# A transformer layer on eight cores: softmax sums in column groups, and the first loads two at a time

**Trace summary.** How to read it: one execution, slowest core, us unless ns; L and a number is a source line. 1 busy time by engine, 2 the same in 40 slices (tenths; PEclk the granted TensorE clock), 3 DMA queues, 4 the chain that set the end, 5 groups by cost and what they waited for, 6 DMA issues and landing times.

```text
span 1828.3 us, 22539 instructions; the slowest of 8 cores (1825.9 to 1828.3 us)
## 1 busy us (share of the span) xinstructions
PE 1798.1 (98%) x8448; PEld 814.5 (45%) x8448; DVE 711.5 (39%) x841; ACT 536.4 (29%) x539; POOL 143.4 (8%) x252
## 2 busy tenths in 40 slices
PE   6999999999999999999999999999999999999997
PEld 2444444444444444434444444444444444444444
DVE  5436777777666666688620000000000030210315
ACT  0135556555555555672211111111110000000001
POOL 3001000000000011010000000000000000000011
PEclk9999999999999999999999999999999999999999
DMA  9934323223253324375876544545544485565776
GB/s 162 161 71 76 61 56 67 55 56 61 59 99 60 53 38 62 57 115 152 230 165 112 81 73 77 79 73 80 75 75 70 75 161 88 95 106 76 156 128 177
DMA packets 70889, 172.45 MB, mean 94 GB/s; under 512 B 22912, under 2 KB 22912, under 8 KB 68480
## 3 DMA queue, kind: packets, MB, share of 16 engines
q0 software_dynamic: 29952, 109.07, 39.4%
q1 hardware_dynamic: 39680, 59.85, 12.6%
q10 hardware_dynamic: 1152, 2.10, 0.5%
HBM read 248.58 MB, written 27.26 MB: 151 GB/s over the span
## 4 chain that ended last, share of the span: by engine, by line
PE 97%; DMA 1%; ACT 1%; DVE 0%; issue 0%; DVEq 0%; POOL 0%; ACTq 0%; POOLq 0%
PE ps L784 24%; PE ps L755 23%; PE ps L469 12%; PE ps L460 12%; PE ps L464 6%; PE ps L607 6%; PE ps L658 6%; PE ps L725 5%; PE ps L744 2%; PE ps L627 1%; PE ps L617 1%; DMA W<-wvc 1%; ACT X L874 0%; PE ps L800 0%; DVE X L1042 0%
## 5 line engine op out<-in xcount | busy, mean ns | idle before, releaser
L755 PE MATMUL ps<-X,W 128*128 128x512 bf16 x1920 | 414.6, 379 | 0.0
L784 PE MATMUL ps<-W,H 128*128 128x512 bf16 x1904 | 412.1, 379 | 0.0
L874 ACT ACTIVATE X<-ps,neg_b 128x1024 bf16<-128x1024 f32 x256 | 284.5, 1112 | 242.1 <-PE ps L658 232.6
L1042 DVE TENSOR_TENSOR X<-X 128x1024 f32<-128x1024 f32 x224 | 274.4, 1225 | 180.1 <-ACT X L874 169.9
L755 PEld LDWEIGHTS ps<-X,W 128*128 128x128 bf16 x1920 | 187.8, 98 | 226.6
L784 PEld LDWEIGHTS ps<-W,H 128*128 128x128 bf16 x1904 | 186.3, 98 | 224.6
L1121 DVE TENSOR_TENSOR X<-ps,bo_bc 128x512 f32<-128x512 f32 x24 | 16.6, 691 | 662.0 <-PE ps L784 660.3
L469 PE MATMUL ps<-W,H 128*128 128x512 bf16 x768 | 188.9, 382 | 15.3 <-DMA W<-wvc 15.3
L917 ACT ACTIVATE H<-ps,b_sb 128x1024 bf16<-128x1024 f32 x64 | 71.3, 1114 | 353.1 <-PE ps L755 347.6
L607 PE MATMUL ps<-X,H 128*128 128x512 bf16 x512 | 152.2, 379 | 2.0 <-ACT X L874 1.7
L658 PE MATMUL ps<-X 128*128 128x512 bf16 x480 | 142.7, 379 | 0.5 <-DVE nprod L986 0.4
(11 more groups left out here) (119 smaller groups left out, 1081.4 us busy)
## 6 DMA issues: line engine op xcount, KB each, us to landing
W<-p1t POOLq DMA_DIRECT2D x62, 512.0 KB, 5.9
W<-p2n POOLq DMA_DIRECT2D x60, 512.0 KB, 8.5
H<-xtc POOLq DMA_DIRECT2D x16, 512.0 KB, 50.7
W<-wqt POOLq DMA_DIRECT2D x16, 512.0 KB, 7.8
xpieces<-xn SPq DMA_DIRECT2D x32, 256.0 KB, 3.9
xbo_scr<-xpieces SPq DMA_DIRECT2D x32, 256.0 KB, 4.3
H<-xbo_scr SPq DMA_DIRECT2D x8, 1024.0 KB, 7.1
x_scr<-H SPq DMA_DIRECT2D x8, 1024.0 KB, 4.9
```

Source lines behind the costliest of these rows:

```text
L755: ins = t.matmul(bank[b0 + c], wslab[ring(ho)][:, half(i, 128)], X[:, i * 1024 + c * 512:i * 1024 + (c + 1) * 512], start=(i == 0), stop=( ...
L784: ins = t.matmul(bank[s], hid[k][:, half(s, 128)], w[:, half(i, 512)], start=(k == 0), stop=(k == (31 if p == 3 and s == 7 else 63)))
L874: a.activation(out=pbuf[n % 3], in_=pair[turn(h, tc) % 2], func=AF.Exp, bias=neg_b[:, h:h + 1]).then_inc(a_exp, 1)
L1042: v.tensor_add(acc, acc, pbuf[n % 3]).then_inc(d_acc, 1)
```

**Starting point.**

| what | before |
|---|---|
| time, median of 3 runs | 1830.33 us (1829.89 to 1830.41) |
| time of the profiled execution | 1830.17 us |
| its span on the slowest core | 1828.3 us |
| TensorE busy | 1798.1 us (98%) |
| VectorE busy | 711.5 us (39%) |
| ScalarE busy | 536.4 us (29%) |
| GpSimd busy | 143.4 us (8%) |
| share of the chain of waits on TensorE | 97% |

**Reference program.**

```python
q = (x @ Wq.T + bq) * cos(rot)          # per head, 128 wide
k = (x @ Wk.T + bk) * sin(rot)
v = x @ Wv.T + bv
scores = q @ k.T / sqrt(128) * spiral_weight[head]
attn = softmax(scores)                  # over the 2048 keys
x = layernorm(x + (attn @ v) @ Wo.T + bo)
h = gelu(x @ proj1.T + proj1_bias)
x = layernorm(x + h @ proj2.T + proj2_bias)
```

**Change tried.** The sums of heads 0 to 12 are computed in four column groups: group c holds in its 32 partitions the sums of 256 of the 1024 rows, from eight matmuls with 32 columns of ones. ScalarE copies 128x256 in place of 128x1024, and VectorE takes one reciprocal of 128x256 in place of four. GpSimd's queue then stores one partition of each group to DRAM (4x256) and loads the 1024 values back into every partition of `rec`. The multiplication waits for that, and moves from step 7 to step 11 of the next head. At the start, the queue issues the third to sixth piece only as earlier ones land, so that two are on the way at a time; the biases of V are loaded after the first Wv piece has landed; and TensorE runs six matmuls whose result nobody reads between the landing of the first x piece and the wait for the first Wv piece. The statistics of the layer norms share memory with the new tile `rec4`.

```diff
     consts = nc.dram_tensor("consts", [128, 68], F32, kind="ExternalInput").ap()
     xbo_scr = nc.dram_tensor("xbo_scr", [1024, 2048], F32, kind="Internal").ap()
     x1_scr = nc.dram_tensor("x1_scr", [1024, 2048], F32, kind="Internal").ap()
+    rec_scr = nc.dram_tensor("rec_scr", [4, 256], F32, kind="Internal").ap()
     r2_scr = nc.dram_tensor("r2_scr", [1024, 512], F32, kind="Internal").ap()
     out = nc.dram_tensor("out", [1024, 2048], F32, kind="ExternalOutput").ap()
...
         b2_bc = sbuf("b2_bc", [128, 2048], F32)
         bo_bc = sbuf("bo_bc", [128, 2048], F32)
-        ln_st = [sbuf(f"ln_st{i}", [128, 24 if i < 7 else 30], F32) for i in range(8)]
+        rec4 = sbuf("rec4", [128, 256], F32)
+        ln_st = [rec4[:, i * 24:i * 24 + (24 if i < 7 else 30)] for i in range(8)]
         ln_mv = [sbuf(f"ln_mv{i}", [128, 2], F32) for i in range(8)]
         ln_cols = sbuf("ln_cols", [128, 24], F32)
         ln_sd, ln_rs, ln_nm = [[ln_cols[:, k * 8 + i:k * 8 + i + 1] for i in range(8)]
...
         s_bo = sem("s_bo")
         s_bv = [sem("s_bv0"), sem("s_bv1")]
         s_b2 = sem("s_b2")
+        s_rst, s_rec = sem("s_rst"), sem("s_rec")
         s_xt = [sem(f"s_xt{i}") for i in range(8)]
         s_x = [sem(f"s_x{i}") for i in range(16)]
         s_xp = [sem("s_xp0"), sem("s_xp1")]
...
         d_trig, d_const, d_v = sem("d_trig"), sem("d_const"), sem("d_v")
         d_nsel, d_nprod = sem("d_nsel"), sem("d_nprod")
         d_acc, d_hl, d_norm = sem("d_acc"), sem("d_hl"), sem("d_norm")
+        d_rec = sem("d_rec")
         d_xbo, d_r1 = sem("d_xbo"), sem("d_r1")
         d_mv1, d_x1bf = sem("d_mv1"), sem("d_x1bf")
         d_r2, d_mv2, d_nm2 = sem("d_r2"), sem("d_mv2"), sem("d_nm2")
...
                             in_=bvr[:, half(c, 512)].to_broadcast([128, 512]),
                             ).then_inc(s_bv[c % 2], 16)
+            e.wait_ge(s_wv[0], 16)
             load_bv(0)
             load_bv(1)
             e.wait_ge(d_v, 18)
...
                 e.dma_start(out=dst, in_=src, max_dma_last_dim=8192).then_inc(done, 16)
             for g in range(4):
+                if g == 1:
+                    e.wait_ge(s_x[4], 16)
                 load(H[:, half(g, 2048)], xtc[g], s_x[g])
+                if g == 1:
+                    e.wait_ge(s_wv1[0], 16)
                 load(wslab[2 + g], wvc[g], s_wv[g])
+                if g == 0:
+                    e.wait_ge(s_x[0], 16)
                 load(H[:, half(4 + g, 2048)], xtc[4 + g], s_x[4 + g])
+                if g == 0:
+                    e.wait_ge(s_wv[0], 16)
                 load(wv1[g], wvc[4 + g], s_wv1[g])
             load(wk[0], wkt[0], s_wk[0])
             load(wslab[1], wqt[0], s_wq)
...
                 load(H[:, half(i, 2048)], xtc[i], s_x[i])
             load(wk[1], wkt[1], s_wk[1])
             for h in range(16):
+                if 2 <= h < 15:
+                    e.wait_ge(d_rec, h - 1)
+                    e.dma_start(out=rec_scr[:], in_=rec4[0:128:32, :]).then_inc(s_rst, 16)
+                    e.wait_ge(s_rst, 16 * (h - 1))
+                    e.dma_start(out=rec, in_=rec_scr.rearrange("a b -> (a b)").unsqueeze(0)
+                                .to_broadcast([128, 1024])).then_inc(s_rec, 16)
                 if h < 15:
                     if h < 14:
                         e.wait_ge(pe_k, 4 * (h + 1))
...
+            t.wait_ge(s_x[0], 16)
+            for _ in range(6):
+                t.matmul(bank[7], H[:, half(0, 128)], H[:, half(0, 512)], start=True, stop=True)
             for g in range(4):
                 for a in range(16):
                     c, blk = V_SEQ[a]
...
             def denom(h, dst):
                 t.wait_ge(d_hl, h + 1)
+                if h < 13:
+                    for part in range(2):
+                        for c in range(4):
+                            ins = t.matmul(dst[32 * c:32 * c + 32, 0:256], ones_sq_sb[:, 0:32],
+                                           hl[:, half(4 * part + c, 256)],
+                                           start=(part == 0), stop=(part == 1))
+                    ins.then_inc(pe_den, 1)
+                    return
                 for sc in range(2):
                     for part in range(2):
                         ins = t.matmul(dst[:, half(sc, 512)], ones_sq_sb[:],
...
             def denom_out(h, src):
                 a.wait_ge(pe_den, h + 1)
-                a.activation(out=rec if h < 15 else rec15, in_=src, func=AF.Copy).then_inc(a_den, 1)
+                if h < 13:
+                    a.activation(out=rec4[:], in_=src[:, 0:256], func=AF.Copy).then_inc(a_den, 1)
+                else:
+                    a.activation(out=rec if h < 15 else rec15, in_=src,
+                                 func=AF.Copy).then_inc(a_den, 1)
             a.wait_ge(d_v, 16)
...
             def normalise(h):
                 v.wait_ge(a_av, h + 1)
+                if h < 13:
+                    v.wait_ge(s_rec, 16 * (h + 1))
                 v.drain()
                 v.tensor_mul(pool_a[h], avraw if h < 15 else avraw15,
                              rec if h < 15 else rec15).then_inc(d_norm, 1)
...
                         v.wait_ge(a_exp, n + 1)
                         v.drain()
                         v.tensor_add(acc, acc, pbuf[n % 3]).then_inc(d_acc, 1)
-                    if 0 < h < 15 and 3 <= tc <= 6:
-                        recip(h - 1, tc - 3)
-                    if 0 < h < 15 and tc == 7:
+                    if 0 < h < 14 and tc == 3:
+                        v.wait_ge(a_den, h)
+                        v.reciprocal(rec4[:], rec4[:]).then_inc(d_rec, 1)
+                    if h == 14 and 3 <= tc <= 6:
+                        recip(13, tc - 3)
+                    if 0 < h < 15 and tc == (11 if h < 14 else 7):
                         normalise(h - 1)
                     if 0 < h < 12 and tc in (1, 8, 10) and (h, tc) != (11, 10):
                         if h == 1 and tc == 1:
...
                         if s == 0:
                             v.wait_ge(s_r2r, 128)
                         v.drain()
-                        v.bn_aggr(ln_mv[s][:], ln_st[s][:]).then_inc(d_mv2, 1)
+                        v.bn_aggr(ln_mv[s][:], ln_st[s]).then_inc(d_mv2, 1)
                         v.wait_ge(a_sd2, s + 1)
                         v.reciprocal(ln_rs[s][:], ln_sd[s][:])
                         v.drain()
```

**Predicted.** The prediction took TensorE, 98% busy, to bound the kernel. From 1830.3 us it subtracted 5 for the sums and 2.5 for the start, giving about 1822.8 us, range 1817.5 to 1828.0.

**Outcome.** About level: a run takes 0.21% less time than it did.

| what | before | after |
|---|---|---|
| time, median of 13 runs each | 1830.2 us | 1826.78 us |
| ratio, 95% interval | | 0.9979 (0.997 to 0.9988) |
| time of the profiled execution | 1830.17 us | 1825.84 us |
| its span on the slowest core | 1828.3 us | 1824.3 us |
| TensorE busy | 1798.1 us | 1787.1 us |

The kernel became faster by about 3.8 us by the ratio (0.0021 of 1830 us). In some runs the cores of a die show a lower clock and a longer time; such runs and cores are left out of all ratios and readings, but not of the medians.

The account below looks back on a forecast made before the run.

Parts of the forecast that it names:

- the sum: The forecast's arithmetic for the whole kernel: 1830.3 - 5 (sums of 13 heads) - 2.5 (start), about 1822.8 us.
- TensorE sets the end: Whole kernel: TensorE is 98% busy and the chain of waits lies 97% on it, so TensorE time removed counts.
- The price of a sum on TensorE, 0.86 us against 0.42 to 0.5: One head's sums on TensorE: 0.86 us before, about 0.42 or 0.5 after; 0.4 us in each of 13 heads, 5 us.
- The work on VectorE lies off the path: In the heads: ScalarE's shorter copy and VectorE's reciprocal, a quarter of the columns, lie off the path.
- The way through DRAM fits: Step 3 to step 11 of a head: two small transfers, 4 to 10 us each, should fit in some 22 us.
- the strongest way to a slower kernel: Spread sums land after step 11, VectorE stops, 13 heads grow about 1 us each: about 1843 us; slower had chance 0.04.
- The start, 5 us earlier with 2 to 3 us given back: Kernel start: first matmul at about 10.5 us in place of 15.30, 2 to 3 us given back, net 2.5 us.
- The giving back: At the start: next pieces issued late for the fifth and ninth column of work, and slow biases, return 2 to 3 us.

**Why the prediction was half right.**

The forecast was 7.5 us less, 5 from the sums and 2.5 from the start; about 3.8 us less was measured (ratio 0.9979, interval 0.997 to 0.9988). The main cause of the gain is the sums: with the sums changed and the old start, the ratio was 0.998, and in the changed kernel the stretch of the heads is shorter by 3.80 to 3.85 us on each of the eight cores. The start gave nothing: the heads begin 0.03 us earlier in the mean of the cores, and 0.69 us later in a second profile of the same start. So the measured time lies inside the stated range of 1817.5 to 1828.0 us only because that range was wide: one of the two gains is missing, and the other is short by a wait that the sum did not have.

**TensorE sets the end.** Right. What the heads no longer take of TensorE comes off the time: 3.8 us in the heads and 3.8 us by the ratio, at the end of 1800 us of work.

**The price of a sum on TensorE, 0.86 us against 0.42 to 0.5.** Right. A head gains 0.42 us wherever nothing else is in the way. The forecast of 5 us in 13 heads was, if anything, low: with the multiplication by the reciprocals in step 9 of a head in place of step 11, all 13 heads gain it, 5.53 us together. The Trainium skill, in "TensorE: Matmul & The Clock Gate", Part 3, Packing small matmuls, says that matmuls on different column groups of the array overlap, and gives 2.38 times for three groups of 512 columns. The trace agrees: four matmuls of 512 columns in four groups start at 238.68 us in the kernel before and the next work at 238.91, 0.23 us, where four full ones took 0.86 us.

**The work on VectorE lies off the path.** Here the first step failed. The forecast took the move of the multiplication from step 7 to step 11 for free, since VectorE is busy 39% of the time, and asked only whether the transfers through DRAM would be done by then. It did not ask what VectorE has to do next. In step 12 it picks the norms for the next head, and TensorE waits for the result. The multiplication, 1.23 us, stood in front of it. That cost about 0.23 us in five heads and 0.51 us in one, 1.7 us together. With the multiplication in step 9 and all else the same, the loss was gone in each of these heads on all cores, and the kernel took 1824.82 us (ratio 0.9969). Of the heads that lost nothing, 3 and 13 pick a step later, and 8 to 12 are some 3.3 us longer.

**The way through DRAM fits.** Right: 1.7 and 5.4 us at the median against a room of some 22 us, and the strongest way to a slower kernel, sums that land too late, did not come.

**The start, 5 us earlier with 2 to 3 us given back.** The first half was right in kind and smaller: the first matmul that counts begins 3.5 us earlier in the mean (11.82 us against 15.32), and the first block of 32 takes 7.85 us against 9.06. The giving back was mis-sized: it was all of it. Before the second block of 32, four pieces and the first bias have to land, about 2.1 and 0.26 MB. In the old kernel the last of them landed at 21.3 us, and TensorE was in its first block until 24.2. In the changed kernel the last landed at 22.3 us, and TensorE, done with its first block, stood still for 2.0 to 3.8 us. On six of the eight cores it then came back at half its clock, which the sum did not have: the second block took 8.4 to 8.8 us there in place of 7.07. At the third block it was level with the old kernel (31.02 us against 31.12 in the mean).

That the next pieces come late because they are issued late, as the prediction said, is so, but it is not all. With only the first pair sent ahead and the rest issued freely, the second weight piece landed 2.4 us sooner (19.9 us against 22.3 on the same four cores), but the first bias 3.5 us later (22.6 us against 19.1), and the second block waited for that and began no sooner (23.51 us against 22.51). With the biases loaded at the front, the first block began 2.6 us later and the heads at the same time (-0.11 us). With the biases not loaded at all, the second weight piece landed at 19.8 us and the heads began 2.54 us earlier. So in every order that was run the last of the needed bytes landed at 21.2 to 22.9 us, and only leaving bytes out brought it forward. The Trainium skill, in "DMA: Bandwidth & Descriptors", Queues, rings and completion order, has each transfer engine take turns between the queues that have work. The trace agrees in part: on core 4 the biases, on another queue, landed 5.8 and 10.3 us after their issue, while the weight piece issued with them took 10.3 us; but behind freely issued pieces the same biases took 10.8 and 13.7 us on core 0, so turns between queues are not the whole account.

**Open.** Whether another order of the same bytes gains something was not tried. The fifth piece, which is not needed before the third block, was on its way together with the second weight piece in the changed kernel, and no run held it alone back; nor did a run send the biases ahead of freely issued pieces once the first pair had landed. The same start gave -0.03 and +0.69 us in two profiles, so less than about 0.7 us is not told apart there. No run tells why the last head, 15, is longer by about 0.2 us in each variant.

**What to carry to other kernels.**

When an operation moves on an engine that is mostly idle, look at what that engine does next and who waits for it; a free share of 60% did not help an operation of 1.23 us that stood right before the one on the path. At a start that loads bound, write down the bytes that have to land before each block of work: here every order that was run only moved the wait from one transfer to another, and leaving 0.5 MB out took 2.5 us off. Where a block waits for two things, look up both before judging a run: one came 2.4 us sooner and the block did not, because of the other. A small gain that recurs is best read by a marker in each round, which here told 0.19 from 0.42 us where whole times scatter by up to 1.8 us.

**What the runs showed of the hardware.**

Eight matmuls of 256 columns with 32 columns of weights, two rounds over four column groups that accumulate, take 0.34 us from first start to the next work. On core 4, after 3.7 us without a matmul, the granted clock of TensorE from 22.5 to 25.5 us was 0.50, the lower of its two levels (1.2 GHz), and 1.00 again in the stretch from 25.8 us on; so a wait of 3.7 us cost 1.5 us more (8.61 us against 7.07 for a block). A releaser that the trace names can be wrong where a wait is for several things: VectorE was named for 3.69 us in which it had long delivered, and another queue's wait for the same transfer showed the real one. In the run with the pieces issued freely the same name was right: the block began 0.15 us after VectorE's first addition on every core, and the second weight piece had landed over 2.3 us before that.
